# One gathered tile in fifteen taken as copied columns, and the gathered rows added by TensorE in PSUM

### What is the reference?

```python
def _egnn_conv(x, src, dst, edge_attr, W_msg, W_edge, W_root, b):      # layers 0 and 1
    msg = x[src] @ W_msg + edge_attr @ W_edge
    agg = jax.ops.segment_max(msg, dst, num_segments=x.shape[0])
    agg = jnp.where(jnp.isneginf(agg), 0.0, agg)
    return agg + x @ W_root + b
...
    h = jax.nn.relu(edge_attr @ W1.T + b1)                              # layer 2
    w = h @ W2.T + b2
    msg = w * x[src]
    agg = jax.ops.segment_sum(msg, dst, num_segments=x.shape[0])
    return jax.nn.relu(x @ Ws.T + bs + agg @ Wn.T + bn)
```

### What does the change do?

In the last tile of each round GpSimd gathers no rows. The transposed features of all nodes now stay in SBUF (`feat_all`, features on partitions, one column per node; before, they went through HBM), and the 128 columns that the tile needs are copied one by one into `col_rows`: ScalarE copies 100, 96 or 92 of them (layers 0, 1, 2), in three portions per round, VectorE the rest in one portion, for the round ahead. Each column's number is read from SBUF into a register of the engine that copies. In layers 0 and 1 TensorE multiplies these columns by `W_msg` into the edge term's PSUM, and adds the other gathered rows there by a product with the identity; VectorE's scan reads PSUM. In layer 2 TensorE transposes the columns and VectorE copies them to their place. ScalarE's copies of the factors are gone: the scan and the one-hots read them in place. SyncE has four small loads of indices more in each round.

```diff
+ACT_COLS = [[(0, 36), (36, 68), (68, 100)], [(0, 32), (32, 64), (64, 96)], [(0, 32), (32, 64), (64, 92)]]
+DVE_COLS = [(100, 128), (96, 128), (92, 128)]
+COL_R, COL_C = RING - 1, SB - 1
+POOL_TILES = [SB - (r == COL_R) for r in range(RING)]
...
+        def copy_columns(kind, copy, side, begin, end):
+            for first in range(begin, end, MAX_REGS):
+                stop = min(first + MAX_REGS, end)
+                _, cols = nc.values_load_multi_w_load_instructions(
+                    idx_row[0:1, first:stop], engines=[kind], min_val=0, max_val=N - 1,
+                    skip_runtime_bounds_check_because="src holds node numbers")
+                for lane, col in zip(range(first, stop), cols):
+                    last = copy(col_rows[:, side, lane:lane + 1], feat_all[0:D, bass.ds(col, 1)])
+            return last
...
+            def load_idx(i, begin, end, loaded):
+                lanes = src[begin:end, bass.ds(i * (RING * SB) + (COL_R * SB + COL_C), 1)]
+                with nc.allow_non_contiguous_dma("one index of each lane"):
+                    sp.dma_start(idx_row[0:1, begin:end], lanes.rearrange("p o -> o p")).then_inc(loaded, 16)
...
                         if not first:
-                            pool.wait_ge(scanned[k], (i - 1) * RING + r + 1)
+                            pool.wait_ge(scanned[k] if k == 2 else term_ready[k], (i - 1) * RING + r + 1)
                         pool.sem_inc(gather_turn, 1)
-                        for c in range(SB):
+                        for c in range(POOL_TILES[r]):
                             pool.indirect_dma_start(
...
+                def add_rows(i, r, side):
+                    pe.wait_ge(gathered[k][r], (i + 1) * 16 * POOL_TILES[r])
+                    cols = POOL_TILES[r] * D
+                    last = nc.tensor.matmul(term[r][:, 0:cols], ident[:, :], flat(rows_ring[:, r, 0:POOL_TILES[r], :]),
+                                            start=False, stop=r != COL_R)
+                    if r == COL_R:
+                        pe.wait_ge(act_copied[k], (i + 1) * RING)
+                        pe.wait_ge(dve_copied[k], i + 1)
+                        last = nc.tensor.matmul(term[r][:, COL_C * D:COL_C * D + D], col_rows[:, side, :],
+                                                MSG_W[k][:, :], start=False, stop=True)
+                    last.then_inc(term_ready[k], 1)
...
+                        act.wait_ge(act_idx_loaded[r], (k * ITERS + i + 1) * 16)
+                        if not early:
+                            act.wait_ge(term_ready[k], (i - 2) * RING + COL_R + 1)
+                        act.sem_inc(act_turn, 1)
+                        copy_columns(mybir.EngineType.Activation, nc.scalar.copy, side, *ACT_COLS[k][r]
+                                     ).then_inc(act_copied[k], 1)
...
-                        v.tensor_tensor(flat(rows_ring[:, r]), term[r][:, 0:BD], flat(rows_ring[:, r]), join
-                                        ).then_inc(combined[k], 1)
+                        if k == 2:
+                            dve.wait_ge(gathered[k][r], (i + 1) * 16 * POOL_TILES[r])
+                            if r == COL_R:
+                                v.tensor_copy(rows_ring[:, r, COL_C, :], turned_ps[:, 0:D]).then_inc(cols_kept, 1)
+                                dve.wait_ge(cols_kept, i + 1)
+                            v.tensor_tensor(flat(rows_ring[:, r]), term[r][:, 0:BD], flat(rows_ring[:, r]), ALU.mult
+                                            ).then_inc(combined[k], 1)
...
+                            row = rows_ring[:, r, c, :] if k == 2 else term[r][:, c * D:c * D + D]
                             v.scalar_tensor_tensor(out=state_ring[:, r, c, :], in0=before_this,
-                                                   scalar=keep_ring[:, r, c:c + 1], in1=rows_ring[:, r, c, :],
+                                                   scalar=keep[:, bass.ds(b * SB + c, 1)], in1=row,
                                                    op0=op0, op1=op1
...
+                        if first and r == 0:
+                            copy_lanes(0, 0, True)
+                        if r == first and not last_one:
+                            copy_lanes(i + 1, 1 - side, first)
```

More of the change, by code:

```diff
@@ L47 @@
 ZERO_ROW = P * T
+MAX_REGS = 32
+ACT_COLS = [[(0, 36), (36, 68), (68, 100)], [(0, 32), (32, 64), (64, 96)], [(0, 32), (32, 64), (64, 92)]]
+DVE_COLS = [(100, 128), (96, 128), (92, 128)]
+HEAD, TAIL = 3, 2
+PAIRS = (ITERS - HEAD - TAIL) // 2
+COL_R, COL_C = RING - 1, SB - 1
+POOL_TILES = [SB - (r == COL_R) for r in range(RING)]
 NT = -(-N // P)
@@ L65 @@
 FAR = float(1 << 20)
-assert NT % (NB * NRING) == 0 and NITERS > 3 and ITERS > 3
+assert NT % (NB * NRING) == 0 and NITERS > 3 and ITERS == HEAD + 2 * PAIRS + TAIL and HEAD % 2 == 1
 def gnn_program(nc, x, src, dst, ea32, ea17, w1_msg, w1_root, w1_edge, w2_msg, w2_root, w2_edge,
@@ L84, in gnn_program @@
         running = dram("running", [P * T + 1, D])
-        feat_dram = [dram(f"feat_dram{k}", [D, NPAD]) for k in range(3)]
         node_row_dram = dram("node_row_dram", [HI, P], I32)
@@ L119, in gnn_program @@
         hid_ring = sb("hid_ring", [D + 1, RING, SB * P])
+        idx_row = sb("idx_row", [1, P], I32)
+        col_rows = sb("col_rows", [D, 2, P])
         row_ring = sb("row_ring", [P, NRING, NB], I32)
@@ L202, in gnn_program @@
         LAYERS = range(3)
-        src_loaded = [[sem(f"src_loaded_{k}_{r}") for r in range(RING)] for k in LAYERS]
-        attr_loaded = [[sem(f"attr_loaded_{k}_{r}") for r in range(RING)] for k in LAYERS]
+        src_loaded = [sem(f"src_loaded_{r}") for r in range(RING)]
+        attr_loaded = [sem(f"attr_loaded_{r}") for r in range(RING)]
         gathered = [[sem(f"gathered_{k}_{r}") for r in range(RING)] for k in LAYERS]
-        dumped = [[sem(f"dumped_{k}_{r}") for r in range(RING)] for k in LAYERS]
+        dumped = [sem(f"dumped_{r}") for r in range(RING)]
         gather_turn = sem("gather_turn")
-        keep_copied = [sem(f"keep_copied_{k}") for k in LAYERS]
         term_ready = [sem(f"term_ready_{k}") for k in LAYERS]
-        combined = [sem(f"messages_ready_{k}") for k in LAYERS]
+        combined = {2: sem("messages_ready_2")}
         state_step = [sem(f"state_step_{k}") for k in LAYERS]
         scanned = [sem(f"batch_scanned_{k}") for k in LAYERS]
+        act_idx_loaded = [sem(f"scalar_indices_loaded_{r}") for r in range(RING)]
+        dve_idx_loaded = sem("vector_indices_loaded")
+        cols_kept = sem("turned_columns_kept")
+        act_turn, dve_turn, idx_turn = sem("scalar_turn"), sem("vector_turn"), sem("index_turn")
+        act_copied = [sem(f"columns_copied_by_scalar_{k}") for k in LAYERS]
+        dve_copied = [sem(f"columns_copied_by_vector_{k}") for k in LAYERS]
         state_init = [sem(f"state_init_{k}") for k in LAYERS]
@@ L243, in gnn_program @@
         root_kept = sem("root_terms_kept")
-        feat_stored = {k: [sem(f"features_stored_{k}_{q}") for q in range(NRING)] for k in (0, 1, 2)}
-        prev_loaded = {k: [sem(f"features_loaded_{k}_{q}") for q in range(NRING)] for k in (1, 2, 3)}
+        s_feat_ones = sem("feature_ones_rows_ready")
         store_ready = [sem(f"store_rows_ready_{k}") for k in PHASES]
@@ L264, in edge_loop, with sided_loop @@
                 body(i, False)
+        def sided_loop(eng, body):
+            for i in range(HEAD):
+                body(i, i % 2, i == 0, i < 2, False)
+            with eng.Fori(0, PAIRS) as j:
+                body(j * 2 + HEAD, 1, False, False, False)
+                body(j * 2 + (HEAD + 1), 0, False, False, False)
+            for i in range(ITERS - TAIL, ITERS):
+                body(i, i % 2, False, False, i == ITERS - 1)
         def node_loop(eng, body):
@@ L269, in node_loop, with skewed_steps @@
                 body(i, False)
+        def skewed_steps(iters, ring, lead, follow, start=None):
+            steps = iters * ring
+            lead(0, 0, True)
+            for b in range(steps):
+                i, r = divmod(b, ring)
+                if start:
+                    start(i, r, i == 0)
+                if b + 1 < steps:
+                    lead((b + 1) // ring, (b + 1) % ring, b + 1 < ring)
+                follow(i, r, i == 0)
         def skewed_loop(eng, iters, ring, lead, follow, ahead=1, start=None):
@@ L292, in skewed_loop, with node_tile @@
                 body(i, False, iters - i)
-        def node_batch_t(i, q):
-            return bass.ds((i * NRING + q) * (NB * P), NB * P)
+        feat_cols = feat_all[:, :].rearrange("d (p t) -> d t p", t=NT)
+        def node_tile(rows, i, q, c, n=1):
+            return feat_cols[0:rows, bass.ds((i * NRING + q) * NB + c, n), :]
+        def copy_columns(kind, copy, side, begin, end):
[7 more added lines that the diff above has]
+            return last
         def node_cols(i, q):
@@ L356, in node_phase @@
                     sp.wait_ge(s_noderow_w, 16)
[L357 to L361, removed]
```

(128 more changed lines are left out.)

62 lines of the change are left out of this document (25 added, 37 removed).

### What did one profiled run look like?

How to read it: one execution, slowest core, us unless ns; L and a number is a source line. 1 busy time by engine, 2 the same in 40 slices (tenths; PEclk the granted TensorE clock), 3 DMA queues, 4 the chain that set the end, 5 groups by cost and what they waited for, 6 DMA issues and landing times.

```text
span 12679.8 us, 138413 instructions
## 1 busy us (share of the span) xinstructions
PE 7050.6 (56%) x26735; PEld 5559.1 (44%) x26735; DVE 5478.1 (43%) x13727; ACT 1286.7 (10%) x4110; POOL 9474.2 (75%) x9984
## 2 busy tenths in 40 slices
PE   5545455454545533333333333347777777777777
PEld 4444444444444533333333333335555555555555
DVE  6555555555555333333333333343333333333332
ACT  1000000000000000000000000011111111111111
POOL 5777777777777677777777777767777777777777
PEclk5555555555555555555555555555555555555555
DMA  3333333333333333333333333333333333333333
GB/s 116 92 92 92 92 92 92 92 92 92 91 92 92 107 92 92 92 92 92 92 92 92 92 92 92 92 106 87 86 87 86 86 87 86 87 87 86 86 87 93
DMA packets 980877, 1162.54 MB, mean 92 GB/s; under 512 B 504974, under 2 KB 752752, under 8 KB 980602
## 3 DMA queue, kind: packets, MB, share of 16 engines
q0 software_dynamic: 319200, 490.93, 20.0%
q1 hardware_dynamic: 661546, 671.36, 15.8%
q10 hardware_dynamic: 112, 0.04, 0.0%
HBM read 651.86 MB, written 509.46 MB: 92 GB/s over the span
## 4 chain that ended last, share of the span: by engine, by line
POOL 43%; issue 35%; DMA 11%; DVE 10%; POOLq 1%; PE 0%; SPq 0%; DVEq 0%; ACT 0%; ACTq 0%
POOL rows_ring L441 41%; DMA rows_ring<-table,src_ring 10%; DVE state_ring L971 7%; DVE rows_ring L956 3%; POOL agg L476 2%; POOLq L263 0%; PE bank L531 0%; PE bank L506 0%; SPq L345 0%; DVEq L955 0%; DMA agg<-running,row_ring 0%; DMA fix_vals<-running,fix_row 0%; POOLq L439 0%; DMA running<-fix_vals,fix_row 0%; DVE act_t L850 0%
## 5 line engine op out<-in xcount | busy, mean ns | idle before, releaser
L441 POOL DMA_INDIRECT rows_ring<-table,src_ring x9675 | 9172.6, 948 | 3066.5 <-issue 2785.6
L586 PE MATMUL bank<-w_edge_sb,attr_ring 32*128 32x96 f32 x12900 | 3150.5, 427 | 2459.1 <-DMA attr_ring<-in_ea 2458.1
L956 DVE TENSOR_TENSOR rows_ring<-bank,rows_ring 128x480 f32<-128x480 f32 x1935 | 1272.8, 658 | 6392.4 <-DMA rows_ring<-table,src_ring 6392.4
L586 PEld LDWEIGHTS bank<-w_edge_sb,attr_ring 32*128 32x128 f32 x12900 | 2842.9, 324 | 2701.9 <-issue 2611.1
L971 DVE SCALAR_TENSOR_TENSOR state_ring<-state_ring,keep_ring,rows_ring 128x96 f32<-128x96 f32 x9675 | 3114.3, 322 | 445.3 <-DVE rows_ring L956 126.6
L604 PE MATMUL bank<-attr_ring,w_h_sb 18*96 18x512 f32 x1290 | 1297.4, 1107 | 928.8 <-DMA attr_ring<-in_ea 926.6
L594 PE MATMUL bank<-lo_hot,hi_hot 128*98 128x128 bf16 x3225 | 496.2, 318 | 2019.9 <-DVE hi_hot L950 2019.9
L617 PE MATMUL bank<-w_e_sb,hid_ring 97*128 97x96 f32 x6450 | 1579.1, 432 | 0.0
L617 PEld LDWEIGHTS bank<-w_e_sb,hid_ring 97*128 97x128 f32 x6450 | 1423.6, 328 | 178.8 <-issue 178.8
L594 PEld LDWEIGHTS bank<-lo_hot,hi_hot 128*98 128x98 bf16 x3225 | 360.1, 194 | 2175.5 <-DVE hi_hot L950 2175.5
L749 ACT ACTIVATE keep_ring<-keep_mul,far_below 128x5 f32 (+1 forms) x1290 | 385.5, 299 | 7624.8 <-DVE state_ring L971 7618.2
(11 more groups left out here) (100 smaller groups left out, 986.7 us busy)
## 6 DMA issues: line engine op xcount, KB each, us to landing
running<-state_ring SPq DMA_DIRECT2D x1935, 240.0 KB, 2.0
rows_ring<-table,src_ring POOLq DMA_INDIRECT x9675, 2.5
attr_ring<-in_ea SPq DMA_DIRECT2D x1290, 80.0 KB, 2.2
src_ring<-in_src SPq DMA_DIRECT2D x1935, 2.5 KB, 1.7
attr_ring<-in_ea SPq DMA_DIRECT2D x645, 45.0 KB
feat_dram<-feat_t SPq DMA_DIRECT2D x42, 336.0 KB, 3.4
prev_t<-feat_dram SPq DMA_DIRECT2D x42, 336.0 KB, 3.6
table<-store SPq DMA_DIRECT2D x28, 336.0 KB, 2.8
```

The source lines that it names most:

```text
L441: pool.indirect_dma_start(rows_ring[:, r, c, :], None, table[k][:, :], bass.IndirectOffsetOnAxis(ap=src_ring[:, r, c:c + 1], axis=0),).the ...
L586: last = nc.tensor.matmul(term[r][:, c * D:c * D + D], attr_ring[0:DE0, r, c * P:c * P + P], w[:, :], start=True, stop=True)
L956: v.tensor_tensor(flat(rows_ring[:, r]), term[r][:, 0:BD], flat(rows_ring[:, r]), join).then_inc(combined[k], 1)
```

### How long did it take before?

| | |
|---|---|
| time, median of 3 runs | 12686.82 us (12684.26 to 12689.29) |
| profiled execution, its own time | 12681.61 us |
| its span | 12679.8 us |
| busy share: POOL / PE / DVE / ACT | 75% / 56% / 43% / 10% |
| chain that ended last, by engine | POOL 43%, issue 35%, DMA 11%, DVE 10% |
| DMA, mean over the span | 92 GB/s |

### What happened to the run time?

Run time went down by 3.2%.

The kernel takes 12,274.75 us (median of 4 runs, 12,273.35 to 12,276.26); the kernel before took 12,685.54 us beside it. The ratio is 0.9676, 95% interval 0.9659 to 0.9693: 411 us less, about half of the 800 us in the sum.

A forecast was written before the change was run, and what follows sets the result against it. GpSimd's gathers were taken to bound all three edge phases: 12,687 us less 800 for removed gathers, plus some 15 for starts and stalls, gives 11,900 us. Range 11,800 to 12,750 us, to hold 8 times in 10.

The forecast's parts named there:

- the 800 us in the sum: GpSimd, edge phases: 645 of 9675 gathers removed at 1.24 to 1.25 us each, busy and issue together, save about 800 us.
- all on the path, if the other engines fit a round of 14 gathers: Edge phases: the whole 800 us is saved if the other engines' work fits 17.5 us a round.
- 15 to 16 said: TensorE, layer 0: 9.4 us a round plus some 6 us for three identity products, 15 to 16 us, a tight fit.
- about 14 said: VectorE, layer 0: 10.7 us a round, less three joins of 0.66 us, plus 28 copies and register work, about 14 us.
- Its only priced way to a longer time: ScalarE: at 0.20 us a column, rounds last 20, 19 and 21.5 us, kernel about 13,560 us; chance of slower overall 0.26.
- the 13 to 16 estimated: ScalarE: 92 to 100 copies a round, about 9 us alone, 13 to 16 us with their register loads.

### Why was the prediction right in direction and half in size?

**Main cause, the gain.** GpSimd's issue of gathers sets the time, 1.25 us each, and the change takes 645 of 9675 away. That part held: in layers 1 and 2, where GpSimd stays the bound at 80 or 81 gathers in 100 us, the edge phases became 282 and 261 us shorter, against 269 us for 215 gathers. With the copied columns taken out alone and all the rest of the change kept, the kernel took 12,653 us, 37 us under the 12,690 us of before.

**Main cause, the missing half.** Layer 0 became 125 us longer instead of 269 us shorter. There VectorE's 28 column copies, with the reading of their numbers, take 5.5 us in front of the next batch's one-hots; TensorE, which works in program order, waits for these one-hots before it may go on to edge terms and added rows that don't need them. The loop runs from the scan of a round's first batch over copies, one-hots and count, through TensorE's edge terms, added rows and counts of two batches, to the scan of the next round's first batch. It takes 19.4 us, more than the 17.5 us of 14 gathers. In the kernel before TensorE stood in front of the same count for 1995 of 4,000 us, and GpSimd still issued 80 gathers in 100 us: there VectorE joined the gathered rows, and now TensorE adds them, behind that count. With the count moved one batch later on TensorE alone, the kernel took 11,933 us instead of 12,275; with the one-hots moved ahead of the copies on VectorE alone, 11,977 us.

**The step that failed.** The prediction took 645 gathers at about 1.25 us as 800 us, "all on the path, if the other engines fit a round of 14 gathers". For that condition it compared each engine's work with 17.5 us by itself. These sums were about right: per 19.4 us round of layer 0 TensorE was busy 14.9 us (15 to 16 said), VectorE 12.0 us and 2.1 us of register loads (about 14 said). No engine's work filled the 19.4 us; GpSimd's 17.5 came nearest. What filled it was a loop from one engine to the other and back, made by the order of work on each: the copies stand between two batches of VectorE, the count between two batches of TensorE. That order could be read in the code, and the sum left it out.

**Luck.** The stated range, 11,800 to 12,750 us, held the measured 12,275 us, but the prediction had no term for this loop. Its only priced way to a longer time went through ScalarE, which was not what made layer 0 longer.

**ScalarE.** The strongest case against the change was that a column might cost ScalarE 0.20 us with the reading of its number; the kernel would then have become slower, about 13,560 us. (That sum took 515 us for all outside the edge phases, where the trace before shows 562 us; this does not change its direction.) A column cost 0.16 us: 32 copies start 0.093 us apart and take 3.06 us, behind 1.99 us for reading their numbers.

```profile
3016.32 3.06 ACT L340 COPY col_rows<-feat_all 96x1 f32 x32 [1.99 <-issue]
```

That is about 16 us for 100 columns, the upper end of the 13 to 16 estimated. In the kernel as changed ScalarE did not set layer 0's round: with TensorE's count moved and ScalarE's work unchanged, 342 us went. TensorE's largest wait there is then for ScalarE's columns, 446 us in 3600.

**The wait on GpSimd** that the profile names in layer 0 (391.5 us for index loads that SyncE issues late) was not a cause: with these loads issued a batch earlier the kernel took 12,288 us, no less than the 12,275 us of the kernel as changed, and GpSimd waited 445 us for TensorE instead.

### What carries over to other kernels?

When work moves from the bounding engine to others, a check of each engine's sum against the new round is not enough: follow one buffer round through all engines in program order and add up the longest loop. A block of new work on an in-order engine delays everything listed behind it, and on the other engine an instruction that nobody awaits (here a count) passes that delay on when it stands ahead of work that is awaited; let it trail by one batch. How long a wait is does not tell whether it costs time: the wait for the one-hots was twice as long before the change as after it. When a bound engine begins to wait, the releaser named there may be the last link; an earlier issue of that load tells quickly.

### What did the runs show of the hardware?

Reading column numbers from SBUF into registers (the instruction TENSOR_LOAD in the trace) took 1.96 us for 32 on ScalarE and 2.14 us for 28 on VectorE (medians, layer 0; of ScalarE's four loads in a round three are of 32 and one is of 4), 61 and 76 ns each; in the timeline the engine ran nothing else meanwhile.

```profile
L336 ACTq TENSOR_LOAD <-idx_row x845: 308/1957/2431, 99.4 to 4198.2; - x169
L336 DVEq TENSOR_LOAD <-idx_row x212: 1849/2140/2364, 116.1 to 4190.5; - x106
```

The Trainium skill, in "Runtime: NRT & Kernel Launch", section "Instruction fetch mechanics", gives about 200 ns a register for TENSOR_LOAD even in bulk, and the page describes it as a load from HBM. The runs here, which read from SBUF, show about a third of that.

The clock that TensorE was granted in the records was 1.00 (2.4 GHz) through layer 0 after and 0.50 (1.2 GHz) in layers 1 and 2, with TensorE busy 77, 75 and 82 us in 100; it fell between 4270 and 4290 us, at the end of layer 0's edge phase, where TensorE was busy 8.0 of 20 us. With the count moved it was 1.00 throughout. In the kernel before it was 0.50 in layer 0 (3000 to 3100 us). The products did not get shorter with it: those of 480 columns took a mean of 1088 ns in layer 0 at 1.00, 1087 in layer 1 at 0.50, and 1087 in layer 1 at 1.00 (matmul ends are modelled in the trace). Nor did the kernel's time follow it: of eight executions of the kernel without the copied columns, four had a mean of 1.00 and four of 0.66, and all lay between 12,651 and 12,655 us. So no term of the time is put down to the clock; why the record and the products disagree stays open.
